# Expert results copied out by two engines from one bank per tile, with a restacked attention and a pairwise tile list

### What does this kernel compute?

```python
# softmax attention: 16 query heads and 4 key heads of 16 columns
logits = jnp.einsum('btkgh,bskh->bkgts', q, k)
probs = jax.nn.softmax(logits, axis=-1)
enc = jnp.einsum('bkgts,bskh->btkgh', probs, v)
x = x + enc.reshape(b, t, N * H) @ Wout

# expert layer: 32 experts of 96 hidden columns; a token uses at most 7 of them,
# the fewest whose shares reach 0.8
for w_gu, w_d, ce in experts:          # ce: the token's share of this expert
    g, u = jnp.split(x @ w_gu.T, 2, axis=-1)
    h = jax.nn.silu(g) * u
    acc = acc + h @ w_d.T * ce[:, None]
```

### What was edited?

Expert layer: the share of a token is multiplied into the hidden rows, in the instruction that multiplies gate and up, and no longer into the down product. The down product of the first tile of every pair goes to one PSUM bank and that of the second tile to another, the same two for every pair; ScalarE copies the first to `ys`, VectorE the second. So the down product of a pair waits for the copies of the pair just before it. On ScalarE the copy stands between the Silu and the copy of the hidden rows. The tile list now holds two tiles in a row and each engine reads both with one load; the counting of tiles uses a shift where it compared against a table. Seven pairs of results are scattered ahead of the last batch's rows (four and six before), and some result loads wait for fewer scattered pairs.

Softmax attention: the key matrix is stacked into 64 rows twice where it took 128 rows with zeros, so that the two logit products of a unit use rows 0 to 63 and 64 to 127, and half of the key transposes go. The value products are issued four in a row every second unit where they were two in every unit, with four buffers of probabilities where there were three. Some preparation steps move by a slot or two.

```diff
-COVERED = 2 * TT * RANKS + E
+COVERED = [int(n * TT * RANKS) + (E if n < B else 0) for n in (2, 3, 3.5, B)]
...
-    def tiles_of(self, steps, dst, count, least):
+    def tiles_of(self, steps, dst, count, more):
 
         nc = self.nc
-        steps(nc.vector.tensor_tensor(self.full[:, :, :], count[:, :, None].broadcast_to([P, E, NT]),
-                                      least[:, None, :].broadcast_to([P, E, NT]), ALU.is_ge))
+        steps(nc.vector.tensor_scalar(self.counts[:, 0, :], count, float(more), None, ALU.add))
         steps.settle()
-        steps(nc.vector.tensor_reduce(dst, self.full[:, :, :], AX.X, ALU.add))
+        steps(nc.vector.tensor_scalar(self.counts[:, 1, :], self.counts[:, 0, :], P.bit_length() - 1, None,
+                                      ALU.arith_shift_right))
+        steps.settle()
+        steps(nc.vector.tensor_copy(dst, self.counts[:, 1, :]))
...
+            iota = tables.iota[:, :, None].broadcast_to([P, 2, Q * E])
+            steps(nc.vector.tensor_tensor(both(self.le), twice(self.upto), iota, ALU.is_le))
+            steps(nc.vector.tensor_tensor(both(self.own), twice(self.since), iota, ALU.is_le))
...
-    LOADED = (COVERED // 2, COVERED // 2, (COVERED + TT * RANKS) // 2, PAIRS)
+    LOADED = [COVERED[sum(t >= n for n in (2 * TT, 3 * TT, 3 * TT + TT // 2))] // 2 for t in range(NT)]
...
-        def expert_of(eng, engine, i):
-            n, at = place(i)
+        def place(u):
+
+            n = max(n for n, start in enumerate(starts) if start <= u)
+            return n, u - starts[n]
+
+        def from_list(eng, engine, u, first, most):
+            n, at = place(u)
             if at == 0:
                 routing.wait_tiles(eng, n)
-            return nc.values_load(routing.tab[at:at + 1, n, 0:1], engines=[engine], min_val=0, max_val=E - 1,
-                                  skip_runtime_bounds_check_because="the tile list is clipped to the experts")
+            return nc.values_load_multi_w_load_instructions(
+                routing.tab[at:at + 1, n, first:first + 2], engines=[engine], min_val=0, max_val=most,
+                skip_runtime_bounds_check_because="the list is clipped to the experts and their rows")[1]
+
+        def experts_of(eng, engine, u):
+            return from_list(eng, engine, u, 0, E - 1)
+
+        def rows_of(sp, u):
+            return from_list(sp, mybir.EngineType.SP, u, 2, STORED - P)
...
-                if j == 0 and u >= RING:
+                if u >= RING:
                     sp.wait_ge(y_ready, u - RING + 1)
-                row = nc.values_load(routing.tab[at:at + 1, n, 1:2], engines=[mybir.EngineType.SP], min_val=0,
-                                     max_val=STORED - P,
-                                     skip_runtime_bounds_check_because="the tile list is clipped to the rows")
-                sp.dma_start(xs[:, u % RING, j, :], xs_dram[bass.ds(row, P), :]).then_inc(loaded[u % RING], 16)
+                    sp.wait_ge(y_second, u - RING + 1)
+                for j, row in enumerate(rows_of(sp, u)):
+                    sp.dma_start(xs[:, u % RING, j, :], xs_dram[bass.ds(row, P), :]).then_inc(loaded[u % RING], 16)
...
-            def down(u, experts_of):
+            def down(u, experts):
                 pe.wait_ge(ht_sb, u + 1)
-                if u >= 2:
-                    pe.wait_ge(y_ready, u - 1)
+                if u >= 1:
+                    pe.wait_ge(y_ready, u)
+                    pe.wait_ge(y_second, u)
                 for j in range(2):
-                    ins = nc.tensor.matmul(ps[:, bank_y[u % 2], j * D:(j + 1) * D], hts[:, u % 2, j * P:(j + 1) * P],
-                                           w_d[:, bass.ds(experts_of[j] * D, D)], start=True, stop=True)
+                    ins = nc.tensor.matmul(ps[:, bank_y[j], 0:D], hts[:, u % 2, j * P:(j + 1) * P],
+                                           w_d[:, bass.ds(experts[j] * D, D)], start=True, stop=True)
                 ins.then_inc(down_ready, 1)
...
+            def keep_result(u):
+                act.wait_ge(down_ready, u + 1)
+                results.wait_free(act, u)
+                nc.scalar.copy(results.ys[:, results.at(u), 0, :], ps[:, bank_y[0], 0:D]).then_inc(y_ready, 1)
+
             for u in range(PAIRS + FLUSH):
                 if u < PAIRS:
                     keep_x(u)
                 if 0 <= u - 1 < PAIRS:
                     silu(u - 1)
+                if 0 <= u - 4 < PAIRS:
+                    keep_result(u - 4)
...
             def gated(u):
+                experts = experts_of(dve, mybir.EngineType.DVE, u)
+                dve.wait_ge(loaded[u % RING], 32 * (u // RING + 1))
+                results.wait_free(dve, u)
+                i = results.at(u)
+                for j in range(2):
+                    nc.vector.tensor_copy(results.slots[:, i, j:j + 1], xs[:, u % RING, j, bass.ds(experts[j] + D + E, 1)])
                 dve.wait_ge(silu_done, u + 1)
                 if u >= 2:
                     dve.wait_ge(h_turned, u - 1)
                 else:
                     dve.wait_ge(h_zero, 1)
-                up = ps[:, bank_gu[u % 2], 0:2 * GU].rearrange("p (j n) -> p j n", j=2)[:, :, INTER:GU]
-                nc.vector.tensor_tensor(h[:, u % 2, :, 0:INTER], up, gate[:, u % 2, :, :],
-                                        ALU.mult).then_inc(h_ready, 1)
-
-            def weigh(u):
-                experts_of = [expert_of(dve, mybir.EngineType.DVE, 2 * u + j) for j in range(2)]
-                dve.wait_ge(loaded[u % RING], 32 * (u // RING + 1))
+                for j in range(2):
+                    share = xs[:, u % RING, j, bass.ds(experts[j] + D, 1)]
+                    up = ps[:, bank_gu[u % 2], j * GU + INTER:(j + 1) * GU]
+                    ins = nc.vector.scalar_tensor_tensor(out=h[:, u % 2, j, 0:INTER], in0=up, scalar=share,
+                                                         in1=gate[:, u % 2, j, :], op0=ALU.mult, op1=ALU.mult)
+                ins.then_inc(h_ready, 1)
+
+            def second_result(u):
                 dve.wait_ge(down_ready, u + 1)
-                results.wait_free(dve, u)
-                i = results.at(u)
-                for j in range(2):
-                    nc.vector.tensor_copy(results.slots[:, i, j:j + 1], xs[:, u % RING, j, bass.ds(experts_of[j] + D + E, 1)])
-                for j in range(2):
-                    share = xs[:, u % RING, j, bass.ds(experts_of[j] + D, 1)]
-                    ins = nc.vector.tensor_scalar(results.ys[:, i, j, :], ps[:, bank_y[u % 2], j * D:(j + 1) * D], share,
-                                                  None, ALU.mult)
-                ins.then_inc(y_ready, 1)
+                nc.vector.tensor_copy(results.ys[:, results.at(u), 1, :],
+                                      ps[:, bank_y[1], 0:D]).then_inc(y_second, 1)
 
             nc.vector.memset(h[:, :, :, INTER:], 0.0).then_inc(h_zero, 1)
             for u in range(PAIRS + 6 * TT):
                 if 0 <= u - 4 < PAIRS:
-                    weigh(u - 4)
+                    second_result(u - 4)
                 if 0 <= u - 1 < PAIRS:
...
-    LAG = 2
-    RING = LAG + 1
-    LATE = 6
+    STEPS = UNITS // 2
+    RING = 4
+    LATE = 5
+    TURNS = 26
+    AFTER = (1, 3, 4)
...
-        k_t = sb("k_t", [P, 2 * KV, N], F32R)
+        k_t = sb("k_t", [P, KV, N], F32R)
...
-                g, low = i // 2, i % 2
-                for t in range(TT):
-                    src = k_stack[:, t * KV + g, (1 - low) * SRC:(1 - low) * SRC + P]
-                    ins = nc.tensor.transpose(ps[:, turn_bank(f, i) + 1, t * P:(t + 1) * P], src, ident[:, :])
-                ins.then_inc(k_turned, 1)
+                if i % 2 == 0:
+                    for t in range(TT):
+                        ins = nc.tensor.transpose(ps[:, turn_bank(f, i) + 1, t * P:(t + 1) * P],
+                                                  k_stack[:, t * KV + i // 2, :], ident[:, :])
+                    ins.then_inc(k_turned, 1)
...
-                    ins = nc.tensor.matmul(ps[:, 2 * (u % 2) + j, :], k_t[:, 2 * g + j, st * P:(st + 1) * P],
-                                           q_t[:, 2 * g + jp, :], start=True, stop=True)
+                    rows = slice(j * SRC, (j + 1) * SRC)
+                    ins = nc.tensor.matmul(ps[:, 2 * (u % 2) + j, :], k_t[rows, g, st * P:(st + 1) * P],
+                                           q_t[rows, 2 * g + jp, :], start=True, stop=True)
                 ins.then_inc(logits_ready, 1)
 
-            def values(u, b):
-                g, st, jp = u // GROUP, u // 2 % TT, u % 2
-                if u % GROUP == 0:
+            def values(i, b):
+                g, st = i // TT, i % TT
+                if st == 0:
                     pe.wait_ge(v_copied, KV * b + g + 1)
                     if g >= 1 or not first(b):
                         pe.wait_ge(enc_sb, KV * b + g)
-                pe.wait_ge(exp_done, UNITS * b + u + 1)
```

(106 more changed lines are left out.)

122 lines of the change are left out of this document (56 added, 66 removed).

### What does the profiler show before the change?

The page is one execution under the profiler, slowest core; times in us unless marked ns, Lnnn a source line. Parts: engine busy times, 40 slices in busy tenths (PEclk is TensorE's granted clock), DMA queues, the critical chain, the costliest instruction groups (busy, mean ns, idle before and its releaser), DMA issues. The chain is left out here.

```text
span 1200.9 us, 21193 instructions
## 1 busy us (share of the span) xinstructions
PE 976.8 (81%) x5568; PEld 704.9 (59%) x5568; DVE 694.2 (58%) x2238; ACT 479.0 (40%) x919; POOL 656.4 (55%) x653
## 2 busy tenths in 40 slices
PE   5999988832986899993399998999977876999950
PEld 3666666532875799982343444534327755999840
DVE  4657767844572355578745477564533751555685
ACT  5333365511432244431356564565533421444310
POOL 2576578776647777744610021363565367777760
PEclk9999998955998899996699999999988998999975
DMA  9800012124657777664200001024226477777966
GB/s 330 342 1 1 1 67 88 62 87 145 200 184 267 237 222 218 207 207 156 88 35 31 32 31 37 39 95 192 106 105 204 130 253 258 223 222 215 289 218 225
DMA packets 93521, 181.68 MB, mean 151 GB/s; under 512 B 19273, under 2 KB 74076, under 8 KB 93024
## 3 DMA queue, kind: packets, MB, share of 16 engines
q1 hardware_dynamic: 68832, 114.21, 30.5%
q0 software_dynamic: 24576, 66.13, 14.3%
HBM read 96.36 MB, written 92.27 MB: 157 GB/s over the span
## 5 line engine op out<-in xcount | busy, mean ns | idle before, releaser
L1287 POOL DMA_INDIRECT result_rows<-ys,result_slots x288 | 285.7, 992 | 107.1 <-issue 87.4
L983 POOL DMA_INDIRECT expert_rows<-route_rows,index x224 | 223.2, 996 | 125.4 <-issue 109.2
L1935 ACT ACTIVATE b_probs<-ps 128x1024 f32<-128x1024 f32 x128 | 131.1, 1025 | 72.8 <-PE ps L1780 65.6
L1792 PE MATMUL ps<-b_probs,b_v_pad 128*32 128x512 f32 x512 | 137.6, 621 | 4.2 <-issue 3.0
L1437 PE MATMUL ps<-w_gu,f_xts 128*128 x576 | 114.7, 345 | 2.9 <-issue 2.8
L1437 PE MATMUL ps<-w_gu,g_xts 128*128 x576 | 112.5, 341 | 5.3 <-ACT g_xts L1480 3.8
L1437 PEld LDWEIGHTS ps<-w_gu,f_xts 128*128 128x128 f32 x576 | 99.0, 202 | 5.5 <-issue 5.4
L1437 PEld LDWEIGHTS ps<-w_gu,g_xts 128*128 128x128 f32 x576 | 97.1, 199 | 8.0 <-issue 7.8
L1780 PE MATMUL ps<-b_q_t,b_k_t 128*128 128x512 f32 x256 | 94.0, 450 | 7.4 <-ACT b_probs L1935 4.5
L1480 ACT COPY f_xts<-ps 128x512 f32<-128x512 f32 x72 | 42.1, 585 | 99.8 <-PE ps L1425 99.6
L1456 PE MATMUL ps<-g_w_d,g_hts 128*128 x288 | 77.2, 392 | 3.0 <-DVE ys L1527 3.0
(11 more groups left out here) (361 smaller groups left out, 1925.2 us busy)
## 6 DMA issues: line engine op xcount, KB each, us to landing
parts<-result_rows SPq DMA_DIRECT2D x32, 896.0 KB, 4.6
f_xs<-expert_rows SPq DMA_DIRECT2D x144, 160.0 KB, 2.6
g_xs<-expert_rows SPq DMA_DIRECT2D x144, 160.0 KB
expert_rows<-pad_rows SPq DMA_DIRECT2D x64, 160.0 KB
w_gu<-in_Wgu SPq DMA_DIRECT2D x1, 6144.0 KB, 18.0
expert_rows<-pad_rows SPq DMA_DIRECT2D x1, 5120.0 KB, 40.2
result_rows<-ys,result_slots POOLq DMA_INDIRECT x288, 3.4
f_w_d<-in_Wdown SPq DMA_DIRECT2D x1, 4096.0 KB, 29.3
```

What stands on the lines that cost most here:

```text
L983: self.nc.gpsimd.indirect_dma_start(xs, bass.IndirectOffsetOnAxis(self.index[:, f, t, r:r + 1].bitcast(U32), 0), self.x_rows(f)[:, t, :], ...
L1287: self.nc.gpsimd.indirect_dma_start(self.y_dram, bass.IndirectOffsetOnAxis(self.slots[:, i, j:j + 1].bitcast(U32), 0), self.ys[:, i, j, :] ...
L1792: ins = nc.tensor.matmul(ps[j * PAD:(j + 1) * PAD, bank_values, :], v_pad[:, st, g, :], probs[:, u % RING, j % 2, :], start=(st == 0), sto ...
L1935: nc.scalar.activation(probs[:, u % RING, :, :], ps[:, 2 * (u % 2):2 * (u % 2) + 2, :], ACT.Exp, scale=float(HD) ** -0.5).then_inc(exp_don ...
```

### How long did it take before?

| | us |
|---|---|
| median of 3 runs | 1201.21 |
| lowest and highest | 1200.77 and 1201.86 |
| the profiled execution, its own time | 1202.64 |
| the profiled execution, its span | 1200.9 |
| busy in the span: PE, PEld | 976.8, 704.9 |
| busy in the span: DVE, POOL, ACT | 694.2, 656.4, 479.0 |

### What did the forecast say?

The prediction took TensorE as the limit in the softmax attention and in the expert layers' last phase. From 1201 us it took 72 for attention, added 86 for expert layers and took 3 for scatters: 1212 us, range 1172 to 1240.

### Faster or slower?

The kernel now needs 3.3% more time.

The changed kernel took 1241.24 us (median of 8 runs, 1238.39 to 1243.93) where the kernel before took 1201.06 (median of 8, 1199.33 to 1204.38): the ratio is 1.033, with a 95% interval of 1.0314 to 1.0346. It is 40 us slower. The forecast was 1212 us in a range of 1172 to 1240, so the side was right and the size was not.

A forecast was written before the change was run, and what follows sets the result against it.

The forecast's parts named there:

- The stall of the expert layers: Expert layers, last phase: down product waits for Silu and result copy, some 0.8 us per pair, 46 pairs, 37 us per layer.
- 6 us net: Expert layers, earlier pairs: shifted routing steps delay the last phase about 8 us per layer; reading by pairs returns 2.
- Its sum of 86 us for both layers: Expert layers: 43 us longer per layer, from the down product's stall and the later start of the last phase.
- a gain of 4 us for the list read by pairs: Expert layers: reading the tile list by pairs gives 2 us back per layer.
- 0.43 us per unit off for the value products: Softmax attention: four value products in a row take about 1.1 us, saving 0.43 us per unit, 55 us over 128 units.
- 0.2 for the logit products: Softmax attention: logit products on separate row groups may overlap, saving 0.2 us per unit, 25 us; no profile row showed it.
- the 7 us forecast: Softmax attention: the key transposes that go save 7 us of TensorE's work.
- about 190 had been forecast: Softmax attention: TensorE's work falls from 278 us to about 190, close to ScalarE's 168.
- 72 us were forecast: Softmax attention: the whole stage gets 72 us shorter.
- The forecast stage of 222 us: Softmax attention: stage takes about 222 us, since the order of work lets neither TensorE nor ScalarE run full.
- The end of the kernel: End of the kernel: result scatters, no longer behind, give back 3 us.

### Why was the prediction right in side and wrong in size?

**The main cause.** The kernel became 40 us slower because the down product of each pair of tiles lost its second PSUM bank while the copy that empties the bank stands behind a Silu in ScalarE's order. In steady state that Silu starts with the end of this turn's gate and up products and takes 0.33 us, the copy 0.37, and the down product starts 0.19 us after that: a pair takes 3.69 us instead of 2.82. The two expert layers grew by 45.9 and 42.3 us, and the attention between them shrank by 52.0. With only the copy moved ahead in ScalarE's turn the kernel took 1163.2 us instead of 1241.2; with two banks again and the copy left behind the Silu 1146.8 us. So either condition removed takes 78 to 94 us off, which is more than the whole loss of 40; with the whole old output path put back it took 1152.4 us.

**The stall of the expert layers: right.** The prediction saw from the order of ScalarE's work that the down product, which started together with the Silu, would wait for Silu and copy, and gave 0.8 us per pair over the 46 pairs of the last phase of each layer, 37 us. The trace shows 0.87 us per pair, and the last 48 of the 71 spacings between down products grew by 40.2 us in the first layer and 37.9 in the second. For the pairs ahead of them it had 6 us net, and the first 23 spacings grew by 5.2 and 4.4 us. TensorE stands some 18 us ahead of the down products in those first 23 as well, but only 5 us of it is new; the rest is in place of other waits. Its sum of 86 us for both layers stands beside a measured 88.2. That sum holds a gain of 4 us for the list read by pairs; with the old output path beside the rest of the change the layers were 6.8 us shorter than before, so the output path alone costs 95.0 us in the layers, where the prediction had 90.

**What the prediction did not see of it.** It tied the stall to the copy behind the Silu alone. The missing second buffer costs on its own where the copying engine is busy elsewhere: the kernel before, with the down product made to wait for the results of one pair earlier instead of two and nothing else changed, took 1246.8 us, 45.7 more. VectorE weighed there, and TensorE waited for it 25 times, up to 4.7 us, most of all in the last 12 spacings of each layer, which grew by 12.9 and 18.2 us: there sums of results stand ahead of the weighing in VectorE's order. The same place shows where the run with ScalarE's copy moved ahead lost its 16 us to the one with two banks: the last 12 spacings took 38.1 and 40.6 us there, against 30.2 and 31.7 with two banks, and the middle 36 took 102 us in both. TensorE waited 31.0 us in 22 waits for VectorE's copy in that run. No run changed VectorE's copy alone.

The Trainium skill says, in "Perfetto Trace Analysis", section "Matmuls", that independent matmul groups should rotate through different PSUM banks, so that emptying one overlaps the next group's matmuls. The runs here agree: 1146.8 us with rotation against 1241.2 without, and 1163.2 without it where the copy comes first in ScalarE's turn.

**The attention: the terms near, the step from them to the stage wrong.** The prediction took 0.43 us per unit off for the value products and 0.2 for the logit products. Measured: four value products in 1.00 us instead of two in 0.98, which is 0.48 per unit, and two logit products in 0.42 instead of 0.67 us, which is 0.25. The key transposes fell from 15.0 to 8.0 us, as the 7 us forecast. TensorE's work in the stage fell from 278 to 200 us, where about 190 had been forecast; by the measured terms it should have been less than that. The step that failed is the one from there to the length of the stage: 72 us were forecast, and the Exp spans 239.6 us instead of 291.6, 52 less. The forecast stage of 222 us was 190 of work and an allowance of some 30 for the order of work, for which it gave no row. Measured were 200 of work and 42 of idle time in 242 us, where TensorE had been idle for 16 of 294; so each of the two was some 10 us too small.

For the work, two things show. The 128 pairs of logit products are busy for 60.4 us, 0.47 each, and the 64 fours of value products for 75.2 us, 1.17 each, more than the 0.42 and 1.00 us that they take in a row at the full clock. And the granted clock of the stage fell. It was 0.97 over the stage before and 0.93 after, so more of it ran at the 1.2 GHz level. With the same attention code, the same 1260 matmul instructions of the stage were busy for 198.6 us at 0.93 and for 206 to 207 us at 0.89 (in the three kernels with fast expert layers, whose stage took 242.5 to 245.5 us). From these I estimate some 8 us of TensorE's work for the step from 0.97 to 0.93. No run changed the clock alone.

For the idle time, the gain was spread evenly and not kept for the units without inserted work. Of the 127 spacings between Exp starts, the 55 that were at most 1.75 us before went from 87.7 to 66.0 us in sum, 0.40 each, and the 72 longer ones, which hold turns, projections, routing or waits, from 203.9 to 173.6, 0.42 each. The forecast 72 us are 0.56 per unit. Some units gained more: the 39 that now take at most 0.93 us, ScalarE's pace for one Exp, took 75.0 us before and take 35.7. Others grew, 30 of the 127 by 29.3 us in sum. With half of the Exp left out, which took some 54 us of work from ScalarE, the stage lost only 5 us. So it is not ScalarE's work that holds the stage as a whole. That it is the hand-offs and the inserted work in program order is argued from this and from the idle time of TensorE. Which of the inserted steps holds it most was not tried.

The Trainium skill states in "TensorE: Matmul & The Clock Gate", section "Why this matters for your kernels", that matmuls of few rows in separate row groups run concurrently. The trace agrees in kind: two 64-row products take 0.42 us where two 128-row ones took 0.67.

**The stretches beside the attention: not counted.** The stretches ahead of the first Exp and behind the last one grew by 4.4 and 5.5 us, which the prediction had at nothing. With the old attention beside the new expert layers they took 64.1 and 21.6 us against 66.8 and 25.6, so the new attention accounts for 2.7 and 4.0 of it. The first Exp waits for the result scatters of the first expert layer, 7.7 us before and after the change this:

```profile
ACT L1954 <- DMA result_rows<-ys,result_slots: 13.6, 1, 13.6
```

That wait grew by more than its stretch did: with the old attention it was 7.8 us, so ScalarE also reaches it sooner. The first rows of the second layer were waited for 12.3 us in the stretch behind the last Exp, against 6.8 before and 8.4 with the old attention: GpSimd's work in the stage, 85 us against 89 before, did not shrink with it. That its scatters are the reason is argued from the waits, not tried. Together, 20 us of attention, 10 of stretches beside it and 2 of layers are 32 us, against a miss of 29; 2 of the 3 us between them are there because the two profiled executions differ by 42.2 us and the medians by 40.2.

**The end of the kernel: the size right, the reason not borne out.** The prediction gave 3 us back because the scatters of results would no longer be behind, and the stretch from the last gate and up product to the end is 3.2 us shorter, 45.8 for 49.0. But with two banks, where the pairs come as fast as before, it was 45.7 us, and with ScalarE's copy moved ahead 46.3, while with the old output path it was 48.4. So the gain goes with the new output path and not with slower pairs: the last result is copied 8.9 us after the last gate and up product, where its weighing ended 12.6 us after it.

### What carries over to other kernels?

Before a double buffer is given up, find where in the program order of the engine that empties it the copy stands, and what must end first in that turn: the wait then costs that whole chain in every turn of the loop, even where the engine is half idle. Moving the copy to the head of the turn, where its input is already there, is nearly as good as the second buffer, but a second buffer also covers the turns in which that engine is busy with something else. And when the work of the fullest engine in a stage is cut until a second engine comes near it, do not forecast the stage as the remaining work and a round allowance: here 79 us of work gave 52 us of stage, because idle time grew from 16 to 42 us. Such a stage has its own idle time and its own granted clock, and both are terms of the sum with a range of their own.

### What did the runs show of the hardware?

Four fp32 value products of 128x32 by 512 columns in four column groups took 1.00 us in a row, where two took 0.98: the second pair was almost free. Two `F32R` logit products on row groups of 64 took 0.42 us where two on 128 rows took 0.67, a gain of 1.6 and not of 2. The granted clock was 1.0 in these stretches before and after, the 2.4 GHz level. Over the whole attention stage it was 0.97 before and 0.93 after, and 0.89 in the kernels with the same attention and fast expert layers; the same matmul instructions of the stage were busy for 198.6 us at 0.93 and for 206 to 207 us at 0.89. ScalarE's Exp of 128x1024 elements took 1.02 us as one instruction, and three in a row started 0.92 us apart.
